# A causal mask of transposed attention scores: from a matmul on TensorE to a select on GpSimd

## The chip, the cores and the metric

The kernel runs on one core of a Trainium2 chip. The metric is the device time of one execution in microseconds (us). The engines go by their names or by those of the profile: TensorE (PE, with PEld for its weight loads), VectorE (DVE), ScalarE (ACT), GpSimd (POOL) and SyncE (SP, which issues most DMAs).

## What is computed

The reference is one decoder layer over 32 sequences of 128 tokens with 128 features. First a state-space block with a layer norm, then attention with 16 heads of 8 features whose keys and values come from a second input, then a mixture of 8 experts of which each token takes two. The part that matters here is the attention:

```
xq, xk, xv = proj(q, wq), proj(k, wk), proj(v, wv)
scores = einsum('bhqd,bhkd->bhqk', xq, xk) / sqrt(HD)
scores = where(causal, scores, -inf)
probs = softmax(scores)
out = einsum('bhqk,bhkd->bhqd', probs, xv)
```

A query sees the keys up to its own position. The scores of the later keys are left out of the maximum and of the sum.

## The kernel before, in words

The kernel is written with explicit semaphores: each engine has its own program, in order, and waits for numbers of events of the others. The attention stage takes the 32 sequences two at a time, in 16 pairs n; j is 0 or 1, the sequence in its pair. One step of the stage is a `half(n, p, turn, j, has)`, which each engine defines for itself, and `rounds_of_pairs` (line 350) calls them in the order of n and j: the rounds -1 to 3 and the last two written out, those between in a loop of two rounds. The argument `has` says which neighbouring pairs exist. In a half the engines work on different sequences, so that the stage is a pipeline.

TensorE (`half`, line 903) computes the scores of the next sequence, with the queries on the partitions (`scores`, line 816, written S below), in four groups of four heads. It computes the transposed scores of the present sequence, with the keys on the partitions, in four groups as well (`scores_T`, line 837, written T). It multiplies the exponentials of the sequence before by the values (`values`, line 852). The order in a half is S0, T0, S1, T1, S2, values, S3, T2, T3, the output projection (line 875) and `turn_max` (line 830), which transposes the negated maxima of the next sequence. Between them stand the pieces of other pairs: in a half with j = 0 the transposition of the rows for the router (line 884), its logits (line 890) and the front part of pair n + 2 (lines 696 and 705), in a half with j = 1 the counts for the router (lines 897 to 901) and the values' projection (line 712).

Each group of transposed scores begins with a matmul of the identity with `mask_k` (line 844), which writes -30000 over all places where the key is later than the query, into a bank of 512 columns; the scores (line 848) and the negated maxima (line 849) are added to it. The scores with queries on the partitions have the same from `mask_q` (line 823), since their maximum must leave the later keys out.

VectorE (`half`, line 1476) takes the maxima of the four S groups (`reduce_max`, line 1397), divides by the sums (`normalise`), splits the maxima into two bf16 parts (`split_max`, lines 1407 to 1412), copies the turned maxima (`copy_nmT`, line 1417) and adds the residual (line 1428). In halves with j = 1 it also does the layer norm of the pair before (lines 1334 to 1350), the split of the queries and keys of pair n + 2 (`split_qk`, lines 1359 to 1363) and the last part of the routing of pair n - 2 (`route_rows`, lines 1466 to 1474). In halves with j = 0 it does the first parts of the routing (`route_top`, `route_hot`, lines 1441 to 1455). The counts of TensorE wait for line 1455.

ScalarE takes the exponentials of the four T groups from PSUM into `pT[j]` (line 1147), the reciprocal sums (lines 1154 and 1156) and several copies.

GpSimd has in a half with j = 1 the two steps of the layer norm's root (`ln_rstd`, lines 599 and 601) and the four scatters of the routed rows of pair n - 2 (line 625), which wait for VectorE's line 1474 and have a small marker instruction (line 330) ahead of them. In a half with j = 0 it has nothing. At the end of the stage every engine drains and waits for the others (`hand_over`, line 312), because the buffers of the stage are given to the experts; GpSimd, which used none of them, had announced itself at its beginning (line 617).

Of the kernel before, what the change touches and what calls it, by code (L numbers as in the profile page):

```python
# [30 lines left out]
P = 128  # L31
# [4 lines left out]
POOLN = 5 * 2 + 2 + 4 + 4 + 4 + 3 + 4 + 2  # L36
# [8 lines left out]
def build(nc, t, out):  # L45
# [15 lines left out]
    with ExitStack() as ctx:  # L61
        own = [ctx]

        def sb(name, shape, dt=F32):
            return own[-1].enter_context(nc.sbuf_tensor(name, shape, dt))

        def sem(name):
            return ctx.enter_context(nc.semaphore(name))
# [113 lines left out]
        mask_k = sb("mask_k", [P, HG, P], BF16)  # L182
# [82 lines left out]
        s_aprep = sem("act_prep")  # L265
# [24 lines left out]
        t_ps, p_r, pv_ps = sem("t_ps"), sem("p_r"), sem("pv_ps")  # L290
# [4 lines left out]
        c3, rw_ld, rw_t = sem("consts3"), sem("rw_loaded"), sem("rw_turned")  # L295
# [215 lines left out]
        def _(pool):  # L511
# [33 lines left out]
            const(mask_k[:, :, :], [(ALU.is_gt, 0, [[0, HG], [-1, P]], 1, 0.0)], NEG)  # L545
# [71 lines left out]
            pool.drain().then_inc(early_done, 1)  # L617

            def scatter(n, p, j, k):
                if j == 0 and k == 0:  # L620
                    if isinstance(n, int) and n == 0:
                        pool.wait_ge(pad_w, 16 * (NE + 1))
                    pool.wait_ge(r_slot, n + 1)
                    wait_apart(pool, row_c, n + 1, n)
                nc.gpsimd.indirect_dma_start(out=slots, out_offset=bass.IndirectOffsetOnAxis(ap=slot_i[p][:, 2 * j + k:2 * j + k + 1], axis=0),  # L625
                                             in_=row[p][k][:, j, :], in_offset=None).then_inc(sc_d[p], 16)

            def half(n, p, turn, j, has):
                if j == 1 and has(-1):
                    ln_rstd(n - 1, 1 - p, NPAIR)  # L630
                if j == 1 and has(-2):
                    for b in range(2):
                        for k in range(TOPK):
                            scatter(n - 2, p, b, k)
            rounds_of_pairs(pool, half)
            pool.wait_ge(early_done, 5)
# [6 lines left out]
            def scatter_parts(i, q, turn):  # L643
                wait_apart(pool, m_y, i + 1, i + NPAIR)
                nc.gpsimd.indirect_dma_start(out=parts, out_offset=bass.IndirectOffsetOnAxis(ap=part_i[q][:, 0:1], axis=0),  # L645
                                             in_=y_out[q][:, :], in_offset=None).then_inc(p_sc[q], 16)
# [13 lines left out]
        def _(pe):  # L660
# [21 lines left out]
            pe.transpose(bank[5][:, 0:NE], rw_nat[:, :], ident[0:NE, 0:NE]).then_inc(rw_t, 1)  # L682
# [154 lines left out]
            def scores_T(n, p, j, g):  # L837

                m = n * 2 + j
                if g == 0:  # L840
                    pe.wait_ge(nmT_r, m + 1)
                wait(pe, p_r, m * 4 + g - 1)
                b = bank[4 + g % 2]
                pe.matmul(b[:, :], ident_bf[:, :], mask_k[:, :, :], start=True, stop=False)  # L844
                for q in range(HG):
                    h = HG * g + q
                    o = b[:, q * P:(q + 1) * P]
                    pe.matmul(o, stack[p][1][:, j, h, :], stack[p][0][:, j, h, :], start=False, stop=False)  # L848
                    last = pe.matmul(o, sel_max[:, h, :], nm_T[j][:, :], start=False, stop=(q == HG - 1))  # L849
                last.then_inc(t_ps, 1)  # L850

            def values(n, p, j):

                m = n * 2 + j
                pe.wait_ge(p_r, m * 4 + 4)
# [160 lines left out]
        def _(act):  # L1016
# [6 lines left out]
            nc.scalar.activation(a_neg[:, :], a_log[:, :], ACT.Exp).then_inc(s_aprep, 1)  # L1023
# [68 lines left out]
            act.wait_ge(rw_t, 1)  # L1092
# [143 lines left out]
        def _(dve):  # L1236
# [50 lines left out]
            dve.wait_ge(s_aprep, 1)  # L1287
# [349 lines left out]
```

## Time and profile before

| | us |
|---|---|
| median of 3 runs | 767.82 (767.24 to 767.98) |
| the profiled execution | 767.41 |
| its span, first to last instruction | 765.6 |
| state-space block | about 25 to 200 |
| attention stage | about 200 to 486 |
| experts and end | from 486 |
| TensorE busy | 666.7 (87%) |
| VectorE busy | 469.3 (61%) |
| ScalarE busy | 368.6 (48%) |
| GpSimd busy | 289.7 (38%) |

The span is that of one execution taken by the profiler; the times of the runs contain some 1.8 us around it. Busy shares are means over stages that have different limits. The granted clock of TensorE was 1.0 of full speed in most of the attention stage.

### The profile page before, as it was taken

To read this page: it belongs to the slowest core of one execution; us is meant where nothing else is said; L and a number is where in the kernel's file an instruction comes from. 1 tells how busy PE (TensorE), PEld (TensorE's weight loads), DVE (VectorE), ACT (ScalarE), POOL (GpSimd) and SP (SyncE) were. 2 spreads that over 40 slices of the span, in tenths; PEclk is the share of its full clock that TensorE was granted. 3 is DMA by queue.
4 is the path that set the end of the run, shared out by engine and by line. 5 is a ranking of instruction groups with operands and counts; after the bars stand their busy time and mean duration, and the time that the engine had idled before them with its cause. 6 is when DMAs were issued, how large, how long until landed. Compare 5 with 4: busy or idle time off the path is not lost.

```text
span 765.6 us, 22082 instructions
## 1 busy us (share of the span) xinstructions
PE 666.7 (87%) x7006; PEld 579.1 (76%) x7070; DVE 469.3 (61%) x1697; ACT 368.6 (48%) x925; POOL 289.7 (38%) x456
## 2 busy tenths in 40 slices
PE   5999999999599999999999998769999999999930
PEld 5998888888477777777777777648888888888820
DVE  3656666666656777777777786564454544444435
ACT  2454444445144544544455445365555554555516
POOL 8455565554200322222332232422333433433433
PEclk9999999999799999999999999689999999999975
DMA  7899996000675445445555440361111111111145
GB/s 199 132 187 181 179 179 120 0 0 14 160 197 130 118 121 136 126 126 132 134 140 132 112 105 16 108 200 40 41 45 45 41 43 47 41 41 48 31 144 203
DMA packets 116617, 80.30 MB, mean 105 GB/s; under 512 B 42072, under 2 KB 105440, under 8 KB 116576
## 3 DMA queue, kind: packets, MB, share of 16 engines
q1 hardware_dynamic: 111072, 68.68, 41.1%
q0 software_dynamic: 4352, 8.99, 4.0%
q10 hardware_dynamic: 1152, 2.10, 0.7%
q8 instruction: 25, 0.41, 0.2%
q14 instruction: 16, 0.13, 0.1%
HBM read 40.06 MB, written 37.57 MB: 101 GB/s over the span
## 4 chain that ended last, share of the span: by engine, by line
PE 67%; DVE 13%; issue 8%; ACT 5%; DMA 3%; SPq 1%; DVEq 1%; ACTq 0%; POOL 0%; POOLq 0%
PE bank L994 13%; PE bank L1010 8%; PE bank L1001 5%; PE bank L848 3%; PE bank L741 3%; PE bank L722 3%; PE bank L849 3%; PE bank L826 3%; PE bank L860 3%; PE bank L844 2%; PE bank L864 2%; DVE xr L1343 2%; PE bank L778 2%; ACT f_o L1229 2%; DVE stats L1334 2%
## 5 line engine op out<-in xcount | busy, mean ns | idle before, releaser
L1147 ACT ACTIVATE pT<-bank 128x512 f32<-128x512 f32 x128 | 76.4, 597 | 70.6 <-PE bank L849 66.6
L1400 DVE TENSOR_REDUCE mx<-bank 128x4 f32<-128x512 f32 x128 | 86.4, 688 | 37.2 <-PE bank L826 20.9
L994 PE MATMUL bank<-w_all,xeh 128*128 x288 | 108.9, 419 | 0.1
L330 POOL TENSOR_TENSOR spare_pool<-minus_half 1x1 f32<-1x1 f32 x88 | 16.1, 183 | 207.5 <-DVE y_out L1572 118.1
L645 POOL DMA_INDIRECT parts<-y_out,part_i x72 | 70.8, 983 | 31.8 <-issue 30.5
L1010 PE MATMUL bank<-w_all,hT 128*128 x576 | 76.3, 275 | 0.9 <-DVE y_out L1572 0.9
L848 PE MATMUL bank<-stack 72*128 72x128 bf16 x512 | 73.7, 221 | 2.2 <-issue 0.2
L849 PE MATMUL bank<-nm_T,sel_max 128*128 128x128 bf16 x512 | 73.6, 221 | 0.0
L1010 PEld LDWEIGHTS bank<-w_all,hT 128*128 128x128 f32 x576 | 70.0, 192 | 1.3 <-issue 1.3
L625 POOL DMA_INDIRECT slots<-row,slot_i x64 | 62.7, 979 | 19.5 <-issue 19.2
L1565 DVE TENSOR_TENSOR hid<-sg,bank 128x512 f32<-128x512 f32 x72 | 49.5, 688 | 29.3 <-ACT sg L1216 26.4
L994 PEld LDWEIGHTS bank<-w_all,xeh 128*128 128x128 f32 x288 | 54.7, 190 | 11.2 <-issue 0.8
L1221 ACT ACTIVATE hT<-bank 128x512 f32<-128x512 f32 x72 | 43.0, 597 | 41.6 <-PE bank L1001 41.6
L849 PEld LDWEIGHTS bank<-nm_T,sel_max 128*128 128x128 bf16 x512 | 50.6, 99 | 15.6 <-issue 0.6
L826 PE MATMUL bank<-stack 72*128 72x128 bf16 x512 | 50.8, 222 | 9.8 <-DVE mx L1400 4.2
L994 PE MATMUL bank<-w_all,xel 128*128 x144 | 56.9, 395 | 0.0
L826 PEld LDWEIGHTS bank<-stack 72*128 72x128 bf16 x512 | 40.4, 99 | 16.2 <-issue 1.4
L1001 PEld LDWEIGHTS bank<-ident,hid 128*128 128x128 f32 x288 | 34.3, 140 | 22.5 <-issue 15.4
L1001 PE MATMUL bank<-ident,hid 128*128 128x128 f32 x288 | 44.0, 275 | 8.2 <-issue 8.2
L848 PEld LDWEIGHTS bank<-stack 72*128 72x128 bf16 x512 | 50.4, 98 | 0.3
L1209 ACT ACTIVATE xeh<-bank 128x128 fp32r<-128x128 f32 x72 | 20.0, 277 | 60.3 <-DVE y_out L1572 58.8
L599 POOL TENSOR_TENSOR v_eps<-mv,eps_pool 128x2 f32<-128x2 f32 x32 | 6.4, 198 | 110.7 <-DVE mv L1337 110.7
(256 smaller groups left out, 1799.2 us busy)
## 6 DMA issues: line engine op xcount, KB each, us to landing
stack<-scr SPq DMA_DIRECT2D x192, 96.0 KB
slots<-pad_rows SPq DMA_DIRECT2D x8, 2145.0 KB, 31.9
xs_in<-slots SPq DMA_DIRECT2D x72, 65.0 KB, 1.8
y_in<-parts SPq DMA_DIRECT2D x16, 256.0 KB, 5.6
scr<-qk_part SPq DMA_DIRECT2D x16, 192.0 KB, 2.3
scr<-qk_part SPq DMA_DIRECT2D x32, 96.0 KB, 2.4
x_nat<-in_x_dram SPq DMA_DIRECT2D x8, 256.0 KB, 4.7
a_in<-x_nat SPq DMA_DIRECT2D x16, 128.0 KB
```

Of the source, the lines that this page charges most:

```text
L625: nc.gpsimd.indirect_dma_start(out=slots, out_offset=bass.IndirectOffsetOnAxis(ap=slot_i[p][:, 2 * j + k:2 * j + k + 1], axis=0), in_=row[ ...
L645: nc.gpsimd.indirect_dma_start(out=parts, out_offset=bass.IndirectOffsetOnAxis(ap=part_i[q][:, 0:1], axis=0), in_=y_out[q][:, :], in_offse ...
L826: last = pe.matmul(b[:, q * P:(q + 1) * P], stack[p][0][:, j, h, :], stack[p][1][:, j, h, :], start=False, stop=(q == HG - 1))
L848: pe.matmul(o, stack[p][1][:, j, h, :], stack[p][0][:, j, h, :], start=False, stop=False)
L849: last = pe.matmul(o, sel_max[:, h, :], nm_T[j][:, :], start=False, stop=(q == HG - 1))
L994: last = pe.matmul(b[:, :], xx[q][:, :], mine[:, w + part, :], start=(z_ == 0), stop=(z_ == 2))
L1001: last = pe.transpose(bank[3][:, c * P:(c + 1) * P], hid[q % 2][:, c * P:(c + 1) * P], ident[:, :])
L1010: last = pe.matmul(bank[4][:, 0:D], hT[q % 2][:, c * P:(c + 1) * P], mine[:, 0, c * P:(c + 1) * P], start=(c == 0), stop=(c == FC - 1))
L1147: nc.scalar.activation(pT[j][:, g, :], bank[4 + g % 2][:, :], ACT.Exp, scale=HD ** -0.5).then_inc(p_r, 1)
L1221: nc.scalar.activation(hT[q % 2][:, :], bank[3][:, :], ACT.Copy).then_inc(m_hT, 1)
L1400: nc.vector.tensor_reduce(mx[j][:, HG * g:HG * g + HG], bank[2 + g % 2][:, :].rearrange("p (h k) -> p h k", h=HG), AX_X, ALU.max).then_inc ...
L1565: nc.vector.tensor_tensor(hid[q % 2][:, :], sg[q % 2][:, :], bank[2][:, :], ALU.mult).then_inc(m_hid, 1)
```

## The change

The matmul with `mask_k` goes, and so do its constant and the two instructions that made it. In the T groups each head's scores now begin their own accumulation. The exponentials are taken of all scores, the later keys' too, and GpSimd then replaces those of the later keys by zero, in place, with one select for two groups of four heads (`cut_future`). The values wait for the select (`p_cut`) where they waited for the exponentials. GpSimd's half has its selects ahead of the root of the layer norm and between it and the scatters. Since GpSimd now uses `pT`, it takes part in the hand-over at the end of the stage. Two semaphores are folded into others to make room.

```diff
@@ gpsimd
-            pool.drain().then_inc(early_done, 1)
-
             def scatter(n, p, j, k):
...
-                    wait_apart(pool, row_c, n + 1, n)
+                    wait_apart(pool, row_c, n + 1, (4 * (n + 3) if not isinstance(n, int) else 4 * min(n + 3, NPAIR)) + n)
...
+            def cut_future(n, j, pair_of_groups):
+
+                g = 2 * pair_of_groups
+                earlier = max(n - 2, 0) if isinstance(n, int) else n - 2
+                wait_apart(pool, p_r, (n * 2 + j) * 4 + g + 2, n * 4 + j * 2 + pair_of_groups + earlier)
+                nc.gpsimd.affine_select(out=pT[j][:, g:g + 2, :], in_=pT[j][:, g:g + 2, :], compare_op=ALU.is_ge, fill=0.0, base=0,
+                                        pattern=[[0, 2 * HG], [1, P]], channel_multiplier=-1).then_inc(p_cut, 1)
+
             def half(n, p, turn, j, has):
+                if has(0):
+                    cut_future(n, j, 0)
                 if j == 1 and has(-1):
                     ln_rstd(n - 1, 1 - p, NPAIR)
+                if has(0):
+                    cut_future(n, j, 1)
                 if j == 1 and has(-2):
                     for b in range(2):
                         for k in range(TOPK):
                             scatter(n - 2, p, b, k)
             rounds_of_pairs(pool, half)
-            pool.wait_ge(early_done, 5)
+            hand_over(pool)
...
@@ tensor
-                pe.matmul(b[:, :], ident_bf[:, :], mask_k[:, :, :], start=True, stop=False)
                 for q in range(HG):
                     h = HG * g + q
                     o = b[:, q * P:(q + 1) * P]
-                    pe.matmul(o, stack[p][1][:, j, h, :], stack[p][0][:, j, h, :], start=False, stop=False)
-                    last = pe.matmul(o, sel_max[:, h, :], nm_T[j][:, :], start=False, stop=(q == HG - 1))
+                    pe.matmul(o, stack[p][1][:, j, h, :], stack[p][0][:, j, h, :], start=True, stop=False)
+                    last = pe.matmul(o, sel_max[:, h, :], nm_T[j][:, :], start=False, stop=True)
...
-                pe.wait_ge(p_r, m * 4 + 4)
+                pe.wait_ge(p_cut, m * 2 + 2)
```

The rest of the diff takes away the constant (`const(mask_k...)`), lowers the count of constants, and replaces the semaphores `act_prep` (VectorE no longer waits for it) and `rw_turned` (its event is counted by another).

## Rows read from the trace of the kernel before

**Rows 1.** Source line 844, the mask's matmul: durations in ns min/median/max, first and last start.
```profile
L844 PE MATMUL bank<-mask_k,ident_bf x98: 376/379/634, 205.8 to 476.1; 128*128 128x512 bf16 x98
```
**Rows 2.** TensorE's timeline of one pair: start, us, instruction, count, [idle before, releaser].
```profile
403.98 0.22 PE L834 MATMUL bank<-ident_bf,nm_part 128*128 128x128 bf16 x1
...
409.83 0.39 PE L826 MATMUL bank<-stack 72*128 72x128 bf16 x4 [0.39 <-DVE mx L1400]
...
412.09 0.23 PE L834 MATMUL bank<-ident_bf,nm_part 128*128 128x128 bf16 x1
...
413.52 0.38 PE L844 MATMUL bank<-mask_k,ident_bf 128*128 128x512 bf16 x1
413.74 0.22 PE L848 MATMUL bank<-stack 72*128 72x128 bf16 x1
...
415.75 0.38 PE L823 MATMUL bank<-mask_q,ident_bf 128*128 128x512 bf16 x1
...
421.56 0.22 PE L834 MATMUL bank<-ident_bf,nm_part 128*128 128x128 bf16 x1
```
**Rows 3.** VectorE's timeline of the same pair.
```profile
404.23 0.23 DVE L1417 COPY nm_T<-bank 128x128 bf16<-128x128 bf16 x1 [1.61 <-PE bank L834]
...
404.99 0.17 DVE L1455 TENSOR_TENSOR both<-hot 128x16 bf16<-128x16 f32 x1
...
407.80 0.43 DVE L1361 CAST qk_part<-qk_rest 128x512 bf16<-128x512 f32 x1
...
411.78 0.17 DVE L1412 CAST nm_part<-nm_rest 128x16 bf16<-128x16 f32 x1
...
412.69 0.18 DVE L1466 TENSOR_TENSOR picked<-hot,pos 128x32 f32<-128x32 f32 x1
...
414.26 1.29 DVE L1400 TENSOR_REDUCE mx<-bank 128x4 f32<-128x512 f32 x2 [0.35 <-issue]
```
**Rows 4.** Source lines 522 (GpSimd's selects) and 1251 (VectorE), prologue.
```profile
L522 POOL TENSOR_SCALAR_AFFINE_SELECT sel_max<-sel_max x2: 2004/2006/2008, 10.3 to 12.5; 128x2048 bf16<-128x2048 bf16 x2
L522 POOL TENSOR_SCALAR_AFFINE_SELECT ident<-ident x1: 284/284/284, 1.2 to 1.2; 128x128 f32<-128x128 f32 x1
...
L522 POOL TENSOR_SCALAR_AFFINE_SELECT upto<-upto x1: 634/634/634, 3.5 to 3.5; 128x512 f32<-128x512 f32 x1
...
L1251 DVE TENSOR_TENSOR wconv<-cw,w_in x4: 557/714/870, 14.8 to 16.9; 128x384 f32<-128x384 f32 x4
```
**Rows 5.** Timelines of VectorE and GpSimd in the prologue.
```profile
12.53 2.21 DVE L1249 TENSOR_TENSOR wz_l<-w_in,wz_h 128x256 fp32r<-128x256 f32 x1
14.77 2.96 DVE L1251 TENSOR_TENSOR wconv<-cw,w_in 128x384 f32<-128x384 f32 x4
...
15.12 0.71 POOL L522 TENSOR_SCALAR_AFFINE_SELECT mask_q<-mask_q 128x512 bf16<-128x512 bf16 x1
```
**Rows 6.** Timelines of GpSimd and VectorE in the state-space block.
```profile
128.08 0.73 POOL L580 TENSOR_TENSOR w_sb<-w_sb,d_diag 128x256 f32<-128x256 f32 x1
...
128.36 0.42 DVE L1301 SCALAR_TENSOR_TENSOR c_sb<-t_bc,bank 64x256 f32<-64x256 f32 x1
```
**Rows 7.** ScalarE's timeline of the pair of rows 2: exponentials of groups 2 and 3.
```profile
402.35 1.28 ACT L1147 ACTIVATE pT<-bank 128x512 f32<-128x512 f32 x2
...
410.94 1.28 ACT L1147 ACTIVATE pT<-bank 128x512 f32<-128x512 f32 x2 [0.81 <-PE bank L849]
```
**Rows 8.** GpSimd's timeline: first and last of four scatters, and the first of the next pair.
```profile
414.34 1.03 POOL L625 DMA_INDIRECT slots<-row,slot_i  x1 [0.17 <-issue]
...
418.21 0.96 POOL L625 DMA_INDIRECT slots<-row,slot_i  x1 [0.31 <-issue]
...
432.46 1.03 POOL L625 DMA_INDIRECT slots<-row,slot_i  x1 [0.50 <-issue]
```
**Rows 9.** Timelines of TensorE (round 1) and GpSimd (end of the attention stage).
```profile
229.19 0.39 PE L823 MATMUL bank<-mask_q,ident_bf 128*128 128x512 bf16 x1 [0.58 <-DMA stack<-scr]
...
486.11 0.18 POOL L637 IOTA tile_no<- 1x72 f32 x1 [2.20 <-DVEq L314]
```

More of the change, by code:

```diff
@@ L33 @@
 NEG = -30000.0
-POOLN = 5 * 2 + 2 + 4 + 4 + 4 + 3 + 4 + 2
+POOLN = 5 * 2 + 2 + 4 + 4 + 4 + 3 + 4
 POOL1 = 18
@@ L181, in build @@
         mask_q = sb("mask_q", [P, HG, P], BF16)
-        mask_k = sb("mask_k", [P, HG, P], BF16)
         a_in = [sb(f"a_in{p}", [P, 2, 2, D]) for p in range(2)]
@@ L264, in build @@
         s_prep = sem("dve_prep")
-        s_aprep = sem("act_prep")
         s_xtr = sem("x_transposed")
@@ L289, in build @@
         nm_s, nmT_ps, nmT_r = sem("nm_split"), sem("nmT_ps"), sem("nmT_r")
-        t_ps, p_r, pv_ps = sem("t_ps"), sem("p_r"), sem("pv_ps")
+        t_ps, p_r, p_cut, pv_ps = sem("t_ps"), sem("p_r"), sem("p_causal"), sem("pv_ps")
         lnz, inv_r, an_r, o2_ps = (sem(n) for n in ("ln_of_sum", "inv_r", "an_r", "o2_ps"))
@@ L294, in build @@
         early_done = sem("early_phases_done")
-        c3, rw_ld, rw_t = sem("consts3"), sem("rw_loaded"), sem("rw_turned")
+        c3, rw_ld = sem("consts3"), sem("rw_loaded")
         pad_w = sem("pad_rows_written")
@@ L544, in _ @@
             const(mask_q[:, :, :], [(ALU.is_gt, 0, [[0, HG], [1, P]], -1, 0.0)], NEG)
-            const(mask_k[:, :, :], [(ALU.is_gt, 0, [[0, HG], [-1, P]], 1, 0.0)], NEG)
             for p in range(2):
@@ L643, in scatter_parts @@
             def scatter_parts(i, q, turn):
-                wait_apart(pool, m_y, i + 1, i + NPAIR)
+                wait_apart(pool, m_y, i + 1, i + 5 * NPAIR)
                 nc.gpsimd.indirect_dma_start(out=parts, out_offset=bass.IndirectOffsetOnAxis(ap=part_i[q][:, 0:1], axis=0),
@@ L681, in _ @@
             pe.wait_ge(rw_ld, 16)
-            pe.transpose(bank[5][:, 0:NE], rw_nat[:, :], ident[0:NE, 0:NE]).then_inc(rw_t, 1)
+            pe.transpose(bank[5][:, 0:NE], rw_nat[:, :], ident[0:NE, 0:NE]).then_inc(s_wT, 1)
             pe.wait_ge(s_prep, PREP)
@@ L1022, in _ @@
             act.wait_ge(s_w, 16 * 7)
-            nc.scalar.activation(a_neg[:, :], a_log[:, :], ACT.Exp).then_inc(s_aprep, 1)
+            nc.scalar.activation(a_neg[:, :], a_log[:, :], ACT.Exp)
             def hi(n, p):
@@ L1091, in _ @@
                 nc.scalar.activation(dst, src, ACT.Copy).then_inc(s_wTr, 1)
-            act.wait_ge(rw_t, 1)
+            act.wait_ge(s_wT, 5)
             nc.scalar.activation(rw_T[:, :], bank[5][:, 0:NE], ACT.Copy).then_inc(s_wTr, 1)
@@ L1286, in _ @@
             nc.vector.tensor_scalar(dt_half[:, :, :], dt_v[:, :, :], 0.5, None, ALU.mult).then_inc(s_dt, 1)
-            dve.wait_ge(s_aprep, 1)
             nc.vector.scalar_tensor_tensor(out=dt_a[:, :, :], in0=dt_v[:, :, :], scalar=-1.0,
```

## The prediction

> **What bounds the kernel now.** I read the page first (busy shares, the chain that ended last), then the timelines of one pair of batches in the middle of the attention stage, because a share over 766 us says nothing of which engine ends last in that stage. The matmul that goes is found by its source line: 128 of them [rows 1]. In TensorE's timeline [rows 2] a pair runs from one transposition of the maxima (line 834, 403.98) to the next but one (421.56): 17.58 us, made of a first half (403.98 to 412.09, 8.11 us) and a second half (to 421.56, 9.47 us). The page calls TensorE 87% busy, but the reader is to see that the halves have different limits. In the first half TensorE stands idle before the fourth group of scores and the releaser is VectorE's maximum (409.83), while VectorE's own timeline [rows 3] goes without a gap from the copy of the turned maxima (404.23) to the last split step (411.78, 0.17 long), which line 834 at 412.09 waits for. The first half is VectorE's. In the second half VectorE has idle time and TensorE's stream is dense: that half is TensorE's.
>
> **What goes.** From one mask (413.52) to the matmul behind it (413.74) are 0.22 us [rows 2]. 128 times that is 28 us, which is what a reader of the busy share would expect. The four masks of the first half are worth nothing: VectorE is there to cover them, TensorE only idles longer. (Were that cover gone, they would be 0.88 us a pair.) The four of the second half are worth up to 0.88 us. Twelve pairs (rounds 2 to 13) carry all the work described here, so 10.6 us is what they could give if nothing were added.
>
> **What comes.** One select covers two groups, 1024 elements in each of 128 partitions. Two selects of the prologue give 284 ns for 128 elements and 634 ns for 512 [rows 4]: 0.91 ns per element, so 1.10 us (at least 1.0 by the row of 2048 elements halved, at most 1.27, twice 634 ns). Ahead of it stands a marker instruction of some 0.2 us, so an exponential is followed by its select about 0.3 us later. Two of them in each half are 2.6 us with markers; GpSimd has room for that beside its four scatters, and the values that now wait for the select come late in the next half. The sum of GpSimd's time is not the cost.
>
> **The cost is VectorE.** In the prologue VectorE's subtraction of two tensors in SBUF took 2.21 us [rows 5], where the same kind of operation on more elements took 0.557 us at its shortest [rows 4]. It began at 12.53, just as GpSimd's second select of 2048 elements (12.5, 2.0 us, [rows 4]) began, and it ended 0.2 us after that select: it was held for the whole of it. An operation that has one input in PSUM is not held: line 1301 took 0.42 us (128.36) inside a GpSimd addition (128.08 to 128.81) [rows 6]. So of VectorE's operations those with two inputs in SBUF are held (lines 1452, 1455, 1466), and I count the cast from SBUF to SBUF (line 1361) with them; the reductions, line 1417 and line 1428 are not. The hold starts late: the select of mask_q started at 15.12 and took 0.71 us instead of the 0.63 of the other 512-element select, although a VectorE operation that had begun at 14.77 and took 0.557 us was still reading until 15.33 [rows 4, 5]. It can hardly have needed the port before 0.17 us of its time were over.
>
> The Trainium skill's page "SBUF — State Buffer", section "Who interferes with whom", says that a VectorE instruction with two SBUF inputs and a GpSimd instruction that reads SBUF take one shared port by an exclusive lock, for the whole instruction. The 2.21 us agree; the 0.71 us agree only if the lock is taken after the start. What the rule, taken from the start, would make of the time is the first rival below.
>
> **Where the selects meet VectorE**, in a pair as in rows 2 and 3 (I call the transposition at the beginning of a half zero):
> - Second select of the first batch. Its exponentials end at 403.63 (402.35 plus 1.28, [rows 7]). The two masks ahead of zero go, so zero moves up by 0.43; these exponentials start when ScalarE's copy before them is done, so they stay, and their end lands 0.08 after zero. The select runs from 0.37 to 1.47. Line 1455 starts at 1.01 [rows 3], line 1452 just before it; both fall into it, and when it is over they follow one another, so 1455 ends at 1.72 instead of 1.18. VectorE's whole first half is behind it: +0.55 us.
> - First select of the second batch meets the cast (407.80, [rows 3]): 0 if the cast comes first, 0.3 if it comes last; I take 0.15. GpSimd's layer-norm steps now stand behind this select, but the normalisation that waits for them is later still.
> - Second select of the second batch. Its exponentials end at 412.22 (410.94 plus 1.28, [rows 7]), 0.13 after zero; one mask fewer stands before them, so -0.09. The select runs from 0.25 to 1.35. Line 1466 starts at 0.60 (412.69) and is held: 0.6 us. The reduction at 414.26 is the first thing behind the chain of small steps, so it ends at 3.46 after zero, and the third group of scores, which needs it, starts 0.27 later (the same step as from the reduction to 409.83) at 3.73; before, 3.66 (415.75, [rows 2]). The two masks ahead of that point are lost, the two behind it are kept: -0.36 us instead of -0.88.
> - First select of the first batch. It stands behind four scatters, which end at 419.17 (418.21 plus 0.96, [rows 8]), now 0.6 later; it ends just before zero of the next pair: 0, or 0.1 where it holds a split step.
>
> Sum of such a pair: 0.55 + 0.15 - 0.36 = +0.34 us.
>
> Every second pair differs. There GpSimd starts its first scatter 0.50 us after the marker instead of 0.17 [rows 8], and VectorE has no gap (0.35 us at 414.26) ahead of the reduction. The third scores come 0.2 earlier and the second half gains 0.62. But the select behind the scatters ends only 0.76 after zero, the next one starts at 1.04 and needs the port at 1.21, and line 1455 has read its few elements by 1.16. VectorE passes; then the second batch comes earlier and its select costs the cast 0.3. Sum: 0.3 - 0.62 = -0.32 us.
>
> Six of each: +0.1 us. Nothing is gained or lost in the bulk of the stage.
>
> **Edges.** Rounds 0 and 1 have no routing, hence no lines 1452 to 1466, and round 0 runs partly at the lower clock. They could give 3 us, but the scores of batch pair 2 already wait for their stack from DRAM (0.58 us at 229.19, [rows 9]), so I take 1.3. Rounds 14 and 15 have no split of queries and keys, so VectorE has slack in them: 1.2. Together -2.5 us (bounds 0 and -5). At the end of the stage the engines now wait for GpSimd's drain; GpSimd waited 2.20 us there for VectorE [rows 9], which covers it; were it not covered, 1 us. The constant that goes, its two instructions in the prologue, and the semaphores folded together are waited for by nobody: 0.
>
> **Sum.** 0.1 - 2.5 = -2.4 us on the profiled execution's 767.41 us: 765.0; the median of the runs is 0.4 above it, so 765.5 us, 0.3% faster. A measurement of this kernel tells about 0.2% (1.5 us) from no change. Bounds of these terms alone: 762 to 769. Chance 40%.
>
> **Rivals.**
> - Slower: the hold begins with the select's start, so that in every second pair too line 1455 loses (ends at 2.17, 0.99 late). The price is decided at one point, whether the select starts before or after 1.16 us behind zero. Pairs of that kind become -0.62 + 0.99 + 0.1 = +0.47, the others +0.44 with the split step: 5.5 - 2.5 = +3.0, 770.8 us; another 3 us where the 0.50 lead also stands ahead of the selects. By the rule of the Trainium skill quoted above, the whole instruction, this rival would be the outcome. For it: the first part of the chain is VectorE's. Against it: the 0.71 us. Chance 33%.
> - Faster: the selects fall elsewhere. If line 1455 is clear in all pairs, they give -0.2 to -0.32 each: 762 us; if line 1466 is clear too, -0.73 each: 756.5 us. Against it: both selects follow exponentials that end beside zero, and the small steps come 0.6 to 1.0 later. Chance 19%.
> - TensorE sets the pace throughout and all 28 us come back: 740 us. VectorE's gapless half speaks against it: 2%.
> - The change has no effect beyond noise, since TensorE idles exactly where the masks were and VectorE is missed: 767.8 us, 6%.
>
> **Chances.** Faster by over 0.2%: 0.22 of the forecast's 0.40, the third case's 0.19 and the 0.02: 0.43. Within 0.2%: 0.14 of the forecast, 0.03 of the first rival, 0.06: 0.23. Slower: 0.04 and 0.30: 0.34. Both signs hold much of the chance, so the range spans them: 758 to 774 us; it leaves out the lower end of the faster rival and the upper of the slower one. The forecast's own range is 762 to 769.
>
> **What would show it.** Right: selects of 1.1 us on GpSimd; lines 1452 (or 1455) and 1466 with durations far above the 0.18 us of rows 3 in many executions; first halves longer than 8.11 us, second halves shorter than 9.47; more TensorE idle time ahead of lines 826 and 897. Wrong: those lines unchanged, or first halves at or below 8.11 us (the hold doesn't bite); selects of 2 us; scores waiting for the select by way of line 860; or a lower granted clock.

## The result and the profile after

The change makes the kernel slower: 791.72 us (median; 787.7 to 795.07) against 767.53 us before in the same measurement, a ratio of 1.031 (1.029 to 1.034). The prediction was 765.5 us, with a range of 758 to 774. The profiled execution took 794.02 us with a span of 792.3, so 26.7 us more span than before. Nearly all of it comes from the attention stage, and there mostly from VectorE, whose operations are the same as before.

The first part of the page (busy time, share, instructions):

```profile
PE 667.5 (84%) x6941; PEld 579.0 (73%) x6942; DVE 506.2 (64%) x1697; ACT 364.0 (46%) x925; POOL 375.9 (47%) x582
```

VectorE executes the same work for 506.2 us instead of 469.3, 36.9 us more. The groups by line, from 200 to 510 us, show where (line numbers are some five above those of before; after the bar busy time, mean ns of one, idle time before and its releasers):

```profile
L1405 DVE TENSOR_REDUCE mx<-bank 128x4 f32<-128x512 f32 x128 | 85.8, 687 | 29.6 <-PE bank L833 24.9 <-issue 1.5 <-DVE both L1460 0.8
...
L1414 DVE SCALAR_TENSOR_TENSOR nm_rest<-mx,nm_part 128x16 f32<-128x16 f32 x32 | 17.1, 534 | 1.1
L1456 DVE CAST top_f<-top_i 128x4 f32<-128x4 uint32 x15 | 13.5, 901 | 0.1
L1368 DVE TENSOR_TENSOR qk_part<-qk_rest,qk_part 128x512 bf16<-128x512 f32 x14 | 11.6, 826 | 0.5
...
L1471 DVE TENSOR_TENSOR picked<-hot,pos 128x32 f32<-128x32 f32 x14 | 7.9, 566 | 0.0
```

Three of these groups in the kernel before, in the same stretch:

```profile
L1409 DVE SCALAR_TENSOR_TENSOR nm_rest<-mx,nm_part 128x16 f32<-128x16 f32 x32 | 5.6, 175 | 1.1
...
L1466 DVE TENSOR_TENSOR picked<-hot,pos 128x32 f32<-128x32 f32 x16 | 3.0, 185 | 0.0
...
L1451 DVE CAST top_f<-top_i 128x4 f32<-128x4 uint32 x16 | 2.6, 164 | 0.1
```

The reductions, which read PSUM, last 687 ns as before. But `nm_rest`, 16 elements per partition, has a mean of 534 ns instead of 175; `top_f`, four elements, 901 instead of 164; `picked` 566 instead of 185. These three alone make 11.5 + 11.1 + 5.3 = 27.9 of the 36.9 us ((534 - 175) x 32, (901 - 164) x 15, (566 - 185) x 14). A mean hides how: VectorE's and GpSimd's timelines around one split of the maxima, which answer to [rows 3] and [rows 8]:

```profile
432.20 0.17 DVE L1412 TENSOR_SCALAR nm_part<-mx 128x16 bf16<-128x16 f32 x1
432.39 3.01 DVE L1414 SCALAR_TENSOR_TENSOR nm_rest<-mx,nm_part 128x16 f32<-128x16 f32 x1
```
```profile
431.98 0.96 POOL L620 DMA_INDIRECT slots<-row,slot_i  x1 [0.30 <-issue]
432.95 0.18 POOL L328 TENSOR_TENSOR spare_pool<-minus_half 1x1 f32<-1x1 f32 x1
433.09 1.08 POOL L628 TENSOR_SCALAR_AFFINE_SELECT pT<-pT 128x1024 f32<-128x1024 f32 x1
434.15 0.18 POOL L328 TENSOR_TENSOR spare_pool<-minus_half 1x1 f32<-1x1 f32 x1
434.29 1.08 POOL L628 TENSOR_SCALAR_AFFINE_SELECT pT<-pT 128x1024 f32<-128x1024 f32 x1
```

`nm_rest` starts at 432.39, still inside the last scatter, and ends at 435.40, 0.03 after the second select (435.37). It is held through two markers and two selects, and from 0.70 us before the first select's recorded start. Everything behind it waits; TensorE's transposition of the maxima too. Its rows (line 841, formerly 834, [rows 2]):

```profile
397.85 0.23 PE L841 MATMUL bank<-ident_bf,nm_part 128*128 128x128 bf16 x1 [1.78 <-DVE nm_part L1417]
...
406.93 0.23 PE L841 MATMUL bank<-ident_bf,nm_part 128*128 128x128 bf16 x1
...
415.36 0.22 PE L841 MATMUL bank<-ident_bf,nm_part 128*128 128x128 bf16 x1
...
424.99 0.23 PE L841 MATMUL bank<-ident_bf,nm_part 128*128 128x128 bf16 x1
...
435.67 0.23 PE L841 MATMUL bank<-ident_bf,nm_part 128*128 128x128 bf16 x1 [1.76 <-DVE nm_part L1417]
```

Four halves now last 9.08, 8.43, 9.63 and 10.68 us, 37.82 together, where two pairs of before took 35.16 (twice the 17.58 of [rows 2]). The 10.68 contains the hold of 3.01. In the 9.63, `top_f` (415.96, 1.49 us) was held at the beginning of the half: it started while the first select ran (415.14 to 416.22) and ended 0.03 after the second (417.42). The 9.08 contains the last step of the split of the queries and keys (line 1368), which lasted 1.62 us at 402.17, beside a select (402.14 to 403.22), where 0.69 is usual.

The transposition of the maxima also cuts the stage into parts that can be compared. The times are read from its rows in each kernel's timeline; "hand-over" is the first GpSimd instruction behind it (`tile_no`):

| us | before | after |
|---|---|---|
| sixth transposition at | 246.2 | 247.2 |
| from there to the thirtieth (24 halves) | 209.2 | 223.1 |
| from there to the hand-over | 30.8 | 40.7 |
| from there to the end of the span | 279.5 | 281.3 |

So 13.9 of the 26.7 us lie in the 12 middle pairs and 9.9 between them and the hand-over. The hand-over itself, which answers to [rows 9], in the timelines of GpSimd and VectorE:

```profile
505.27 0.96 POOL L620 DMA_INDIRECT slots<-row,slot_i  x1 [0.30 <-issue]
511.02 0.18 POOL L644 IOTA tile_no<- 1x72 f32 x1 [4.78 <-POOLq L312]
```
```profile
510.92 0.49 DVE L1339 BATCH_NORM_STATS2 stats<-xr 128x6 f32<-128x128 f32 x2 [2.27 <-POOLq L312]
```

GpSimd's last instruction ended at 506.23, but its drain let the others go 4.7 us later, and VectorE waited 2.27 us for it.

Views by stretch (columns: busy us of PE, PEld, DVE, ACT, POOL, each with its count, then granted clock, DMA share, GB/s) for the middle pairs and the part behind, first before, then after:

```profile
246.00:455.00 209.00, 196.16 (x3173) 162.45 (x3220) 154.80 (x623) 103.98 (x262) 60.21 (x84) 1.00 0.49 126
455.00:486.00 31.00, 25.51 (x442) 21.18 (x444) 17.66 (x89) 13.19 (x36) 10.01 (x14) 0.94 0.10 28
```
```profile
247.00:470.00 223.00, 192.77 (x3126) 159.48 (x3125) 183.30 (x623) 100.73 (x263) 124.01 (x178) 0.96 0.47 117
470.00:511.00 41.00, 29.62 (x433) 23.91 (x433) 23.74 (x90) 12.70 (x36) 20.45 (x31) 0.76 0.09 24
```

TensorE's granted clock fell too, from 1.00 to 0.96 and from 0.94 to 0.76: for some microseconds at a time it stood at its lower level, 1.2 instead of 2.4 GHz. Whether that is a cause or follows from TensorE's waiting had to be tried.

### The profile page after: what moved, and what is told of

Its sections match the earlier page's. It is cut to its first block, busy times and chain, and to the rows that moved or that the text cites. A ratio compares the mean times of both kernels' runs of the same rounds, so it can differ in the third digit from the quotient of the medians.

```text
span 792.3 us, 22124 instructions
## 1 busy us (share of the span) xinstructions
PE 667.5 (84%) x6941; PEld 579.0 (73%) x6942; DVE 506.2 (64%) x1697; ACT 364.0 (46%) x925; POOL 375.9 (47%) x582
## 4 chain that ended last, share of the span: by engine, by line
PE 56%; DVE 21%; issue 8%; DMA 4%; ACT 4%; SPq 4%; POOLq 1%; DVEq 1%; ACTq 0%; POOL 0%
PE bank L1000 13%; PE bank L1016 8%; PE bank L1007 4%; DVE mx L1405 4%; PE bank L748 3%; PE bank L729 3%; PE bank L866 2%; PE bank L870 2%; PE bank L830 2%; ACT f_o L1235 2%; DVE top_f L1456 2%; PE bank L785 2%; DVE stats L1339 2%; DVE nm_rest L1414 2%; DVE xr L1348 1%
## 5 line engine op out<-in xcount | busy, mean ns | idle before, releaser
L328 POOL TENSOR_TENSOR spare_pool<-minus_half 1x1 f32<-1x1 f32 x152 | 29.0, 191 | 254.3 <-DVE y_out L1577 121.7
L1153 ACT ACTIVATE pT<-bank 128x512 f32<-128x512 f32 x128 | 72.9, 596 | 85.3 <-PE bank L855 84.9
L854 PE MATMUL bank<-stack 72*128 72x128 bf16 x512 | 73.6, 227 | 0.3 <-DVE nm_T L1422 0.3
L628 POOL TENSOR_SCALAR_AFFINE_SELECT pT<-pT 128x1024 f32<-128x1024 f32 x64 | 69.3, 1083 | 0.0
L830 PE MATMUL bank<-mask_q,ident_bf 128*128 128x512 bf16 x128 | 53.1, 415 | 17.8 <-DVE mx L1405 9.6
L833 PEld LDWEIGHTS bank<-stack 72*128 72x128 bf16 x512 | 42.7, 104 | 18.2 <-issue 4.6
L833 PE MATMUL bank<-stack 72*128 72x128 bf16 x512 | 53.6, 230 | 0.0
L854 PEld LDWEIGHTS bank<-stack 72*128 72x128 bf16 x512 | 52.5, 104 | 1.4 <-DVE nm_T L1422 0.5
```

Source lines behind the costliest of these rows:

```text
L628: nc.gpsimd.affine_select(out=pT[j][:, g:g + 2, :], in_=pT[j][:, g:g + 2, :], compare_op=ALU.is_ge, fill=0.0, base=0, pattern=[[0, 2 * HG] ...
L830: pe.matmul(b[:, :], ident_bf[:, :], mask_q[:, :, :], start=True, stop=False)
L833: last = pe.matmul(b[:, q * P:(q + 1) * P], stack[p][0][:, j, h, :], stack[p][1][:, j, h, :], start=False, stop=(q == HG - 1))
L1153: nc.scalar.activation(pT[j][:, g, :], bank[4 + g % 2][:, :], ACT.Exp, scale=HD ** -0.5).then_inc(p_r, 1)
```

## The experiments

All ratios are to the kernel before, run on the same chip. Each time is a median. The table of all kernels stands at the end of this section.

**1. No mask at all.** What does the removed matmul give when nothing is put in its place? The later keys are not left out of the exponentials.

```diff
-                if has(0):
-                    cut_future(n, j, 0)
...
-                pe.wait_ge(p_cut, m * 2 + 2)
+                pe.wait_ge(p_r, m * 4 + 4)
```

> The changed kernel without its selects: the mask's matmul stays away, the values wait for the exponentials as before, GpSimd announces itself at the beginning of the stage as before. It leaves out the causal mask of the exponentials. Theory (VectorE bounds the halves with j = 1, TensorE those with j = 0, and the selects only take time by holding VectorE): first halves stay at 8.1 us, second halves fall from 9.45 to about 8.4 us, the clock stays high, 752 to 757 us. Rival (TensorE is the bound throughout): 128 times 0.22 us come back, 740 us.

Measured: 755.94 us, ratio 0.986 (0.979 to 0.992). TensorE's timeline, the transpositions:

```profile
387.97 0.23 PE L831 MATMUL bank<-ident_bf,nm_part 128*128 128x128 bf16 x1
...
396.13 0.22 PE L831 MATMUL bank<-ident_bf,nm_part 128*128 128x128 bf16 x1
...
404.24 0.23 PE L831 MATMUL bank<-ident_bf,nm_part 128*128 128x128 bf16 x1
...
412.75 0.22 PE L831 MATMUL bank<-ident_bf,nm_part 128*128 128x128 bf16 x1
```

The first half is 8.11 us long (396.13 to 404.24), as before to the hundredth; the second halves around it 8.16 and 8.51 instead of 9.47. The 28 us of matmul are worth about 11. The clock did not stay high throughout, as the expectation had it: one second half lasted 11.69 us (335.03 to 346.73), at a granted clock of 0.71, without any select.

**2. The selects alone.** The kernel before keeps its mask matmul and gets the 64 selects on a spare tile that nobody reads. They start when the exponentials are there, and nobody waits for them.

```diff
+        idle_t = sb("idle_t", [P, 2, 4 * P])
...
-                nc.gpsimd.affine_select(out=pT[j][:, g:g + 2, :], in_=pT[j][:, g:g + 2, :], ...
+                nc.gpsimd.affine_select(out=idle_t[:, :, :], in_=idle_t[:, :, :], ...
```

> The kernel before, mask matmul and all, with the 64 selects added on a spare tile at the same flags; nobody waits for them, and GpSimd announces itself early. Theory (a select that reads SBUF holds VectorE's two-input operations): VectorE's small steps are held as in the changed kernel, 12 to 25 us slower than before (780 to 793 us), although no work was taken from anyone and nobody waits for a select. Rival (the cost of the change is the values' wait for the select, or the drain at the hand-over): no difference to before, 767 to 769 us.

Measured: 784.88 us, ratio 1.024 (1.020 to 1.027). VectorE's groups, from 200 to 510 us as above and in what follows:

```profile
L1479 DVE TENSOR_TENSOR picked<-hot,pos 128x32 f32<-128x32 f32 x15 | 13.2, 877 | 0.0
L1422 DVE SCALAR_TENSOR_TENSOR nm_rest<-mx,nm_part 128x16 f32<-128x16 f32 x32 | 12.1, 378 | 1.1
...
L1464 DVE CAST top_f<-top_i 128x4 f32<-128x4 uint32 x15 | 10.0, 667 | 0.1
```

Neither a wait for the select nor TensorE's clock (0.960 over the whole run, as before) is needed for the loss: GpSimd's work beside VectorE's costs some 18 us by itself.

**3. A memset in the select's place.** GpSimd writes a spare tile and reads nothing but the one element of the marker ahead; the later keys are not left out of the exponentials.

```diff
-                nc.gpsimd.affine_select(out=pT[j][:, g:g + 2, :], ...).then_inc(p_cut, 1)
+                nc.gpsimd.memset(idle_t[:, :, :], 0.0).then_inc(p_cut, 1)
```

> The changed kernel with every select replaced by a memset of a spare tile of the same size: GpSimd writes and reads nothing, the values wait for it all the same, the drain at the hand-over stays. It leaves out the causal mask of the exponentials. Theory (it is the reading that holds VectorE's two-input operations): those run at their usual 0.18 us, at most the cast of the queries and keys is held; about 756 to 762 us. Rival (any GpSimd instruction of 1.1 us holds VectorE, or the wait for GpSimd is the cost): 785 to 795 us as in the changed kernel.

Measured: 779.12 us, ratio 1.015 (1.011 to 1.018). VectorE's groups:

```profile
L1418 DVE CAST nm_part<-nm_rest 128x16 bf16<-128x16 f32 x32 | 18.4, 575 | 1.1
L1413 DVE TENSOR_SCALAR nm_part<-mx 128x16 bf16<-128x16 f32 x32 | 10.7, 333 | 0.1
...
L1457 DVE CAST top_f<-top_i 128x4 f32<-128x4 uint32 x16 | 6.1, 380 | 0.1
L1415 DVE SCALAR_TENSOR_TENSOR nm_rest<-mx,nm_part 128x16 f32<-128x16 f32 x32 | 5.6, 175 | 1.1
L1472 DVE TENSOR_TENSOR picked<-hot,pos 128x32 f32<-128x32 f32 x15 | 2.8, 185 | 0.0
```

The time missed the expectation of 756 to 762 by 17 us; the durations say why in part. Operations with two inputs in SBUF (`nm_rest`, `picked`) are back at their usual times. Those with one input and the output in SBUF are not: the two that write `nm_part` take 333 and 575 ns instead of 167 and 174, `top_f` 380 instead of 164. So a GpSimd instruction that only writes still holds a second kind of VectorE operation. The Trainium skill, page "SBUF — State Buffer", section "Who interferes with whom", divides them like this: two SBUF inputs contend with a GpSimd instruction that reads, and copies, casts and tensor_scalar operations can contend by using both ports for one tensor. Both groups of durations agree. This run's clock (0.937) and its drain take further time; the shares were not parted.

**4. The announcement moved back.** The change, with GpSimd announcing itself at the beginning of the stage as it did before. This order is kept in all further experiments.

```diff
+            pool.drain().then_inc(early_done, 1)
+
             def scatter(n, p, j, k):
...
-            hand_over(pool)
+            pool.wait_ge(early_done, 5)
```

> The changed kernel, but GpSimd announces the end of its use of the stage's buffers at the stage's beginning, as before; its selects are over anyhow before TensorE, which waits for them, announces itself. Theory: the drain waits for the last scatters, some 4.7 us behind the last one's issue, and the other engines wait 2.3 us for it at the hand-over; without it 2 to 3 us faster than the changed kernel, about 789 us. Rival (the drain is covered): no difference, 791 us.

Measured: 787.56 us, ratio 1.027 (1.024 to 1.030), 4 us below the change by medians, though the intervals of the two ratios overlap. The part from the thirtieth transposition to the hand-over falls from 40.7 to 37.8 us, while the 24 halves stay at 223.1, and that is the price of the drain in these two executions: 2.9 us.

**5 and 6. The selects where VectorE reads PSUM.** If VectorE's operations between SBUF and SBUF are what is held, a select costs nothing in a stretch without them. Two versions: one keeps the mask matmul in the first halves (where it is free) and has selects only for the second halves; the other has all 64 selects. GpSimd's half in the second version (without the six lines between `ln_rstd` and the scatters, it is that of the first, whose TensorE writes the mask where j is 1):

```diff
             def half(n, p, turn, j, has):
+                if j == 0:
+                    if has(0):
+                        cut_future(n, 0, 0)
+                    if has(-3):
+                        for k in range(TOPK):
+                            scatter(n - 3, 1 - p, 1, k)
+                    return
                 if has(0):
+                    if has(-2):
+                        pool.wait_ge(rt, (n - 2) * RT + 8)
+                    cut_future(n, 0, 1)
...
+                    if has(2):
+                        pool.wait_ge(q_st, 3 * (n + 2) + 3)
+                    cut_future(n, 1, 0)
+                    if has(-2):
+                        pool.wait_ge(r_slot, n - 1)
+                    cut_future(n, 1, 1)
                 if has(-2):
+                    for k in range(TOPK):
+                        scatter(n - 2, p, 0, k)
```

> Edit: the matmul mask stays for the scores of the first halves (which VectorE bounds, so that it costs nothing there); the selects are left for the second halves alone, and are placed in stretches in which VectorE reads PSUM: the first between the second and the third scatter, the second behind the one-hot operations. GpSimd announces early. Theory (what costs is a select that overlaps VectorE's operations between SBUF and SBUF): first halves stay at 8.1, second halves fall from 9.45 to 8.2 to 8.5 us, nm_rest stays at 0.18 and picked at 0.18 us: 752 to 758 us. Rival (each select costs wherever it stands, half of what the 64 on the spare tile cost, or TensorE's clock falls as soon as matmuls are taken out): 767 to 778 us.

> Edit: no mask matmul at all and all 64 selects, each held back by a wait of GpSimd until VectorE has passed its operations between SBUF and SBUF; two scatters move one half on. GpSimd announces early. Theory (place decides, not number): as the version with selects in second halves alone, first halves 8.1 to 8.4, second 8.2 to 8.6: 752 to 762 us. Rival (number decides, or the granted clock falls with the matmuls gone): near the version of the change with the early announcement, 780 to 790 us, or with a clock at half level for over 30 us, 765 to 780 us.

Measured: 758.79 us, ratio 0.989 (0.986 to 0.991), and 759.71 us, ratio 0.990 (0.986 to 0.993). Both beat the kernel before and the change; the first missed its expectation of 752 to 758 by 1 us. VectorE in the second, with as many selects as in the change:

```profile
L1429 DVE TENSOR_SCALAR nm_part<-mx 128x16 bf16<-128x16 f32 x32 | 7.3, 229 | 0.1
...
L1431 DVE SCALAR_TENSOR_TENSOR nm_rest<-mx,nm_part 128x16 f32<-128x16 f32 x32 | 5.6, 175 | 1.1
...
L1473 DVE CAST top_f<-top_i 128x4 f32<-128x4 uint32 x16 | 3.2, 201 | 0.1
...
L1488 DVE TENSOR_TENSOR picked<-hot,pos 128x32 f32<-128x32 f32 x16 | 3.0, 185 | 0.0
```

The holds are nearly gone with all 64 selects in place; the largest of those left is that of `nm_part`, 229 instead of 167 ns. What is left of them in the first version is instructive: one `ex` operation of two elements is still held there, at 408.09 for 1.82 us, and its half still lasts only 8.66 us (403.62 to 412.28): in second halves VectorE has time to spare. In the second version two halves lasted 12.72 and 12.05 us where the others of their kind took 8.2 to 8.6. In the view by stretch of the first of them, TensorE is busy for 13.85 of 14 us, at a granted clock of 0.63:

```profile
385.00:399.00 14.00, 13.85 (x143) 11.38 (x144) 6.65 (x34) 5.45 (x15) 6.54 (x9) 0.63 0.52 134
```

In the second (440.03 to 452.08) the granted clock was 0.58. So the lower clock took about 4 us in each of these two halves, which TensorE bounds.

**7. The mask matmul kept beside the selects.** Is the clock what made the change slow? This version has the change's selects and the mask matmul as well.

```diff
+                pe.matmul(b[:, :], ident_bf[:, :], mask_k[:, :, :], start=True, stop=False)
```

> Edit: the change with the early announcement, and the mask matmul put back, so that TensorE has its 25 us of work again and the selects cut what is already masked. Theory (VectorE's holds set the halves; the clock is a consequence): the clock is at half level for 10 to 15 us as before, and the time is 783 to 790 us, within 4 us of the 787.6 us without the mask matmul. Rival (the stretches at half clock, some 40 us more of them, are what makes the change slow): 765 to 778 us.

Measured: 795.12 us, ratio 1.038 (1.035 to 1.042), above both expectations. The view by stretch, middle pairs and the part behind:

```profile
246.00:481.00 235.00, 205.41 (x3222) 163.03 (x3219) 202.37 (x624) 104.70 (x263) 126.72 (x181) 1.00 0.45 113
481.00:513.00 32.00, 26.44 (x447) 21.11 (x448) 19.31 (x89) 12.64 (x35) 17.47 (x29) 0.95 0.06 18
```

The clock is back at 1.00 in the middle pairs, and they last 235.1 us instead of 223.1, and 25.9 more than in the kernel before, which has the same matmuls at the same clock. The rival is refuted for them: the loss needs no lower clock. In the change one middle half did stand at 0.61 (310.40 to 323.28); it lasted 12.88 us, 2.2 more than its like with a hold (10.69). The theory's 783 to 790 was too low, since the holds and the mask matmul add up in the second halves (10.9 us), where I had held that one would cover the other. Behind the middle pairs it is otherwise: 31.7 us to the hand-over at a clock of 0.95, against 37.8 without the mask matmul (experiment 4) at 0.82. There the clock may well cost some us; that was not parted from the holds.

This run also shows what two selects in a row do when VectorE does get in between. Its timelines of VectorE and GpSimd around one split:

```profile
438.38 1.81 DVE L1419 SCALAR_TENSOR_TENSOR nm_rest<-mx,nm_part 128x16 f32<-128x16 f32 x1
440.23 1.17 DVE L1422 CAST nm_part<-nm_rest 128x16 bf16<-128x16 f32 x1
```
```profile
439.08 1.08 POOL L632 TENSOR_SCALAR_AFFINE_SELECT pT<-pT 128x1024 f32<-128x1024 f32 x1
...
440.28 1.08 POOL L632 TENSOR_SCALAR_AFFINE_SELECT pT<-pT 128x1024 f32<-128x1024 f32 x1
```

The selects stand as close as in the change, but `nm_rest` ends 0.03 us after the first (440.16), and the next step is held by the second. Four splits of this run go like that; in six others one operation is held through both. The chain loses as much either way: from 438.38 to 441.40 are 3.02 us.

**8. Only the first select moved.** The change's order, but two of the four scatters stand behind the first select of the next first batch, so that it no longer runs directly ahead of the second.

```diff
             def half(n, p, turn, j, has):
                 if has(0):
                     cut_future(n, j, 0)
+                if j == 0 and has(-3):
+                    for k in range(TOPK):
+                        scatter(n - 3, 1 - p, 1, k)
...
                 if j == 1 and has(-2):
-                    for b in range(2):
-                        for k in range(TOPK):
-                            scatter(n - 2, p, b, k)
+                    for k in range(TOPK):
+                        scatter(n - 2, p, 0, k)
```

> Edit: the change with the early announcement, and only the order of GpSimd's queue altered: the last two scatters of a batch pair stand behind the first select of the next first batch, so that this select no longer runs directly ahead of the second one while VectorE splits the maxima. Theory (the first select behind four scatters is the term that was mis-sized): nm_rest's mean falls from 0.53 us to under 0.3 and no nm_rest lasts over 1.5 us; 772 to 782 us. Rival (only the sum of the selects' time matters): 785 to 790 us.

Measured: 778.45 us, ratio 1.012 (1.007 to 1.016), 9 us below experiment 4. `nm_rest` is back at 175 ns; `top_f` (806 ns) is not, because a select still meets it (VectorE's groups):

```profile
L1462 DVE CAST top_f<-top_i 128x4 f32<-128x4 uint32 x16 | 12.9, 806 | 0.1
...
L1420 DVE SCALAR_TENSOR_TENSOR nm_rest<-mx,nm_part 128x16 f32<-128x16 f32 x32 | 5.6, 175 | 1.1
```

**9. One wait.** The order of the change is kept; only the second select of a first batch waits until VectorE has passed `top_f`, `hot` and `both`.

```diff
+                if j == 1 and has(0):
+                    if has(-2):
+                        pool.wait_ge(rt, (n - 2) * RT + 8)
+                    cut_future(n, 0, 1)
                 if has(0):
                     cut_future(n, j, 0)
...
-                if has(0):
+                if j == 1 and has(0):
                     cut_future(n, j, 1)
```

> Edit: the change with the early announcement, the order of GpSimd's queue kept, and one wait added: the second select of a first batch waits until VectorE has passed the one-hot operations (top_f, hot, both), so that it never runs straight behind the first select. Theory (VectorE is not let in between two GpSimd instructions that follow one another, so that nm_rest is held for both selects): no nm_rest lasts over 2 us where it lasted 3.0, top_f returns to under 0.2 us in most pairs, and the time is 768 to 777 us. Rival (each select holds VectorE for itself, and parting them only moves the second hold to another operation): no more than 4 us below the 787.6 us of the version with the early announcement.

Measured: 768.47 us, ratio 1.001 (0.999 to 1.004). One wait takes 19 us off the 787.56 of experiment 4. One of the longest holds left, in the timelines of VectorE and GpSimd:

```profile
418.48 1.82 DVE L1420 SCALAR_TENSOR_TENSOR nm_rest<-mx,nm_part 128x16 f32<-128x16 f32 x1
```
```profile
418.06 0.96 POOL L622 DMA_INDIRECT slots<-row,slot_i  x1 [0.30 <-issue]
...
419.18 1.08 POOL L630 TENSOR_SCALAR_AFFINE_SELECT pT<-pT 128x1024 f32<-128x1024 f32 x1
```

With the second select parted from the first, `nm_rest` is held for 1.82 us at most in the middle pairs and ends 0.04 after the one select (420.26). It was 3.01 with two. The wait does two things at once: it parts the selects, and it puts the second behind VectorE's small steps. Parting alone gives little by experiment 7, where the second select held the next step, and by experiment 2, where a select on the spare tile follows the one before by some 0.4 us and the 24 halves still took 226.3 us; so the place seems to count for most of it, but the two were not tried apart.

**10. Half the selects, not placed.** As the first version of experiment 5 (32 selects, the mask matmul kept in first halves), with the selects in the order of the change.

```diff
             def half(n, p, turn, j, has):
-                if has(0):
-                    cut_future(n, j, 0)
+                if j == 0 and has(0):
+                    cut_future(n, 0, 0)
+                    cut_future(n, 0, 1)
```

> Edit: as the version with selects in the second halves alone (32 selects, the matmul mask kept in the first halves), but the two selects in the order of the change: the first behind four scatters, the second straight behind it, no wait added. Theory (place decides, not number): nm_rest is held for up to 3 us and top_f for up to 1.5 in many pairs, and of the 8.7 us by which the placed version stood below its 767.5 us little is left or it turns into a loss: 765 to 777 us. Rival (the halved number is what made the placed version fast): 756 to 762 us.

Measured: 783.25 us, ratio 1.024 (1.020 to 1.028), beyond the expectation on the slow side. VectorE's groups:

```profile
L1420 DVE TENSOR_SCALAR nm_part<-mx 128x16 bf16<-128x16 f32 x32 | 22.1, 692 | 0.1
L1422 DVE SCALAR_TENSOR_TENSOR nm_rest<-mx,nm_part 128x16 f32<-128x16 f32 x32 | 20.3, 634 | 1.1
```

With the same 32 selects the placed version of experiment 5 took 758.79 us. Place alone is worth 24 us; half the number, unplaced, saves only 4 of the 787.56.

| | median us | to the sixth transposition | 24 halves | to the hand-over | rest of the span |
|---|---|---|---|---|---|
| 1 no mask | 755.94 | 245.3 | 199.4 | 27.4 | 278.6 |
| 2 selects alone | 784.88 | 246.9 | 226.3 | 32.7 | 278.2 |
| 3 memset | 779.12 | 245.0 | 218.6 | 37.3 | 279.6 |
| 4 early announcement | 787.56 | 247.2 | 223.1 | 37.8 | 278.8 |
| 5 placed, second halves | 758.79 | 245.2 | 199.8 | 30.5 | 282.8 |
| 6 placed, all | 759.71 | 244.1 | 208.0 | 29.2 | 278.7 |
| 7 mask kept | 795.12 | 246.0 | 235.1 | 31.7 | 278.5 |
| 8 first select moved | 778.45 | 244.7 | 220.9 | 33.2 | 278.7 |
| 9 one wait | 768.47 | 243.0 | 210.3 | 31.3 | 279.9 |
| 10 not placed | 783.25 | 245.5 | 223.6 | 32.1 | 278.9 |

The parts are those of the profiled execution, which lies up to 4 us from the median. Why the rest of the span is longer in experiment 5 was not followed up.

## Why the prediction was wrong

**What held.** The first halves are VectorE's and the second TensorE's: experiment 1 left the first at 8.11 us, and its 24 halves gained 9.8 us (209.2 to 199.4), beside the 10.6 that the prediction gave as the most. That nearness is in part luck: the ordinary second halves gained 0.96 to 1.25 us, more than the 0.88 allowed, and the one at the lower clock took some 3 us back. A select takes 1.08 us (1.10 forecast, 64 of them in the change). VectorE's two-input operations are held and its PSUM readers are not. All 28 us did not come back.

**The step that failed** is the last of the list of places where selects meet VectorE: the first select of the first batch, which stands behind four scatters, was put at "0, or 0.1 where it holds a split step". In the change it holds `nm_rest` for 2.8 us (3.01 less the usual 0.18) in every second pair from 357 to 433 us. `nm_rest` has two inputs in SBUF, like the operations that the prediction did list, and stood there only as "a split step". The price of a meeting was wrong in two ways. First, the prediction let VectorE pass if its operation needed the port before the select had been running for 0.17 us (its own rows give 0.13: the 0.21 from the select's start to the end of VectorE's operation, less the 0.08 by which the select was longer). The runs show operations held that had started up to 0.7 us ahead of the select's recorded start, during the scatter before it. Second, it priced each select by itself, with one operation. Two selects in a row cost the chain of small steps about 3 us: one hold of 3.01 in the change, two of 1.81 and 1.17 in four splits of experiment 7. The longest `nm_rest` of experiment 9's middle pairs, where the selects are parted, lasted 1.82.

In the other pairs, those of which the prediction says "VectorE passes" (priced -0.32), the meeting was with the cast ahead of lines 1452 and 1455, `top_f`: 1.49 us, 1.3 more than its usual 0.16, where nothing was forecast. Only the cast of 512 elements had been counted among the operations with one input; casts and products of four to 16 elements are held as well (experiment 3). `picked`, forecast to be held for 0.6 us, came nearest: it lasted 0.58 to 0.59 in the halves shown, a hold of 0.4. The last step of the split of queries and keys (line 1363, 1368 in the change) has two inputs in SBUF and was not on the list; it was held for 0.93 us in one of the halves shown.

For two pairs the sum was +0.34 - 0.32 = 0.02 us; measured 37.82 - 35.16 = 2.66. By halves, against 8.11 and 9.47, these are +0.97 (line 1368), -1.04 (the missing masks, with `picked` held), +1.52 (`top_f`) and +1.21 (`nm_rest`, less what the missing masks give). Six times 2.66 is 16 us; the 24 halves show 13.9.

**The edges** were put at -2.5 us. The start was +1.0 us. The drain, said to be covered by a wait of 2.20 us, was not, since it lasts 4.7 us after the last scatter: experiment 4 prices it at 2.9 us. The rest of the 9.9 us before the hand-over are holds in the last rounds (two halves of 10.60 and 10.49 us there) and the lower clock, not parted.

**The rivals.** The slower one had the right sign and the right place (line 1455's neighbourhood) but 770.8 us, since it too ended every hold with its select. It rested on the Trainium skill's rule ("SBUF — State Buffer", "Who interferes with whom") that GpSimd and VectorE exclude each other for the whole instruction; the holds by one select in experiments 2 and 9 agree with it, and the hold of one operation over two selects goes beyond a single instruction. The faster rival, selects that fall clear of VectorE, is what experiments 5 and 6 built: 758.79 and 759.71 us, between its 762 and 756.5. That they fall in between is no proof of its sum: the first keeps half of the masks, and the second has two halves at the lower clock. The lower clock stood in the prediction only as something that would prove it wrong. In the middle pairs it does not make the loss (experiment 7), and it does not follow from the holds either: there it was 1.00 in experiments 2 and 7, which have them, and fell to 0.98 in experiment 1, which has none, and to 0.95 in experiment 6, where hardly any are left. Both of these leave the mask matmul out, as the change does (0.96); what lowers the clock was not settled.

## What to carry to other kernels

Work that moves to an idle GpSimd is priced by what VectorE does between SBUF and SBUF at the same moment, not by GpSimd's busy share: count the meetings by place, and price GpSimd instructions that follow one another by their whole length, since VectorE's chain can lose it in one operation or in several. Place them, by a wait on VectorE's own progress, in stretches in which VectorE reads PSUM; here the place of the same 32 selects decided between 759 and 783 us. And take a mask out only of the half that TensorE bounds: in the other it is free.

## What was not expected of the hardware

- One operation of VectorE can be held through several GpSimd instructions that follow one another: 3.01 us for 16 elements through two selects of 1.08 us with their markers, ending 0.03 us after the second. It is not always so: in four splits of experiment 7 VectorE got in after the first select. What decides it stays open.
- The hold reaches back before the select's recorded start. In the change `nm_rest` started 0.55 us before the end of the scatter and stayed held, while `nm_part`, which started 0.74 before the end of the same scatter (432.20), took its usual 0.17; in the kernel before, an `ex` operation that started 0.29 us before a scatter's end (416.35, scatter from 415.68 for 0.96) took its usual 0.18 us. So it isn't the scatter that holds. The marker ahead of the select started 0.56 us after `nm_rest`, so a hold by the marker would reach back as well. The Trainium skill's page "GPSIMD Engine Reference", section "Instruction dispatch", says that a core of GpSimd goes on to the next instruction as soon as its own share is done; that would fit an early hold, but no run here shows it.
- A drain of GpSimd waited 4.7 us after its last indirect DMA had left the profile (506.23 to some 510.9).
- Operations of four elements are held as fully as large ones: 0.16 us became 1.49.
